# Prologue of a small transformer block: low-rank steps moved into the start's waits, the first batch's gathers and LoRA done in two pairs of chunks

## The chip, the cores and the metric

The kernel runs on one core of a Trainium2 chip. The metric is the device time of one execution in microseconds (us), lower is better. A core has TensorE (PE), VectorE (DVE), ScalarE (ACT), GpSimd (POOL) and SyncE (SP), each with an instruction queue of its own that runs in order. They are ordered against one another by semaphores alone: an instruction waits until a counter has reached a value, and raises another when it is done.

## The reference

Eight sequences of 512 tokens go through an embedding with a LoRA term, an attention with cosine and sine features, and a feed-forward product:

```python
h = W[x] + 2.0 * einsum('dr,rbs->bsd', lora_B, lora_A[:, x])      # W (50257, 256), rank 8
y = layernorm(h)
q, k = tanh(y @ W_Q) * pi/4, tanh(y @ W_K) * pi/4                   # 16 heads, one number each
V = y @ W_V                                                         # 16 heads of 64
# causal sums over cos(k) V and sin(k) V, weighted by cos(q), sin(q), over their denominators
# the sequences of 512 tokens are independent of one another
h = h + W_O heads
lowrank = up_aux @ (lora_up @ (lora_down @ down_aux))               # ranks 50, 4, 100
h = h + layernorm(h) @ W.T + b + layernorm(h) @ lowrank
```

The kernel adds the low-rank matrix (transposed) to the feed-forward weight once, and then has a single product.

## The kernel before

A batch is one sequence: 512 tokens as four chunks of 128, and two pairs of chunks. There are eight batches. The order on every engine is written out by hand in one function for each engine; `run(b, first, last)` is one batch, and in it work of the previous batch (`prev`: output projection, feed-forward) and of the next one (`nxt`: LoRA, statistics, turns, projections) lies between that of batch `b`. Ahead of batch 0 stands a prologue, and it is this and the first batch that the change touches. All PSUM banks are slices of one tensor `ps` with eight banks; a bank that is used for two things is guarded by semaphores.

Operands of the fp32r products are split into a rounded high part and the rest, a low part; ScalarE copies the high part (`y_hi`, `at_hi`, `wqkv_hi`), VectorE subtracts (`y_lo`, `at_lo`, `centred_lo`), and a product is three matmuls for each slab.

The prologue before, engine by engine:

- SP loads the indices, the LoRA weight, the four low-rank factors, waits until the four gathers of batch 0 have landed, and then loads the feed-forward weight (`raw_ff`), the bias and the 1 MB output weight (`raw_wo`). ScalarE's queue has issued the constants and the 1 MB weight of the projections (`wqkv`, kept in the tile `wts`).
- POOL copies the indices of a batch (`idx_cur`), checks that the copy is whole (`idx_seen`), and issues four indirect gathers (line 307), each of 128 rows of 264 numbers: 256 of the embedding and 8 of the LoRA factor. It does so for batch 0 and batch 1, then computes the standard deviations of batch 0.
- TensorE runs six warming matmuls, three column sums of the projection weight in thirds (`w_sums`), one warming matmul, the turn (transpose) of the LoRA columns (`turn_a`, line 417), a warming one, two LoRA products (`lora`), a warming one, the turns of both pairs (`turn_y`, line 449), a warming one, and then four projections (`qkv(b0, 0)` to `qkv(b0, 3)`), with a low-rank product behind the second, third and fourth. In `run` for batch 0 follow `turn_a` of batch 1, step 0 (a projection), the running sums (`k_sums`), `turn_k`, step 1, the column sums of the feed-forward weight (`ff_sums`), and so on to the attention weights.
- VectorE takes the mean off each third (`centre`), copies the LoRA columns four times (`a_copies`), subtracts a low part, stacks (`a_to_stack`), adds the LoRA product to both pairs (`add_lora`), takes the statistics of pair 0 (`norm_stats`), both low parts of y, the statistics of pair 1, two low parts of weights, and then waits for the third low-rank product to add it to the feed-forward weight. `centre_ff` in the first batch takes that weight's mean off.
- ScalarE builds four LoRA tiles, copies high parts in between, evicts the projections (`v_copy`) and the first two low-rank products.

Every matmul but the turns is recorded at line 377, every copy of ScalarE's at line 725, the stacks at 907; the tiles tell them apart. A projection is six fp32r matmuls of 352 columns. A matmul of fp32 operands is recorded as two instructions.

Of the kernel before, what the change touches and what calls it, by code (L numbers as in the profile page):

```python
# [21 lines left out]
ALU = mybir.AluOpType  # L22
ACT = mybir.ActivationFunctionType

P = 128
BATCHES = 8
C = 4
# [75 lines left out]
def tower(nc, idx, table, wqkv, wo, wff, ld_t, lu_t, da, ua_t, lb_t, bias, consts, out):  # L103
    with ExitStack() as ctx:
# [70 lines left out]
        low_ps = ps[:, 6, :]  # L175
# [12 lines left out]
        s_gather = [sem(f"gathered{i}") for i in range(2)]  # L188
        s_arep, s_atp, s_ahi, s_ast, s_lora, s_h1 = (
# [73 lines left out]
        @block.sync  # L263
        def _(sp):
            for i in range(2):
                sp.sem_inc(s_stored[i], 16)
            sp.dma_start(idx_sb[:, :], idx).then_inc(s_idx, 16)
            sp.dma_start(raw_lb, lb_t).then_inc(s_lb, 16)
            for dst, src in ((raw_ld, ld_t), (raw_da, da), (raw_lu, lu_t), (raw_ua, ua_t)):
                sp.dma_start(dst[0:src.shape[0], 0:src.shape[1]], src).then_inc(s_factors, 16)  # L270
            sp.wait_ge(s_gather[0], 16 * C)
            sp.dma_start(raw_ff, wff.rearrange("(k p) n -> p k n", p=P)).then_inc(s_ff, 16)
            sp.dma_start(bias_sb[:, :], bias.partition_broadcast(P)).then_inc(s_bias, 16)
            sp.dma_start(raw_wo, wo.rearrange("(k p) n -> p k n", p=P)).then_inc(s_wo, 16)

            def store(b):

                sp.wait_ge(s_out, added(b, 2))
                rows = out[bass.ds(b.times(T), T), :].rearrange("(c p) n -> p c n", p=P)
                sp.dma_start(rows, outb[:, b.parity, :, :]).then_inc(s_stored[b.parity], 16)  # L280

            def run(b, first, last):
                if not first:
                    store(b + -1)
            iterations(sp, run)
            e = Batch(BATCHES - 1)
            for part in range(3):
                sp.wait_ge(s_out, added(e, part + 1))
                c = tiles(e, part)
                rows = out[e.fixed * T + c.start * P:e.fixed * T + c.stop * P, :].rearrange("(c p) n -> p c n", p=P)  # L290
                sp.dma_start(rows, outb[:, e.parity, c, :]).then_inc(s_stored[e.parity], 16)
            for i in range(2):
                sp.wait_ge(s_stored[i], 16 * (BATCHES // 2 + 1 + 2 * i))
# [3 lines left out]
        def _(pool):  # L297
            def gather(b, fresh=False):
# [4 lines left out]
                pool.wait_ge(s_idxc, done(b, 1, 1))  # L303
# [38 lines left out]
            gather(b0, fresh=True)  # L342
# [32 lines left out]
        def _(pe):  # L375
# [12 lines left out]
            def low_rank(stage):  # L388

                if stage == 0:  # L390
                    pe.wait_ge(s_factors, 16 * FACTORS)
                    pe.wait_ge(s_ylo[0], 2)
                    mm(low_ps[0:4, 0:D], raw_ld[0:100, 0:4], raw_da[0:100, :], start=True, stop=True).then_inc(s_low, 1)
# [206 lines left out]
            for j in (2, 0, 1):  # L600
                w_sums(j)
            b0 = Batch(0)
            keep_warm(1)
            turn_a(b0)
            keep_warm(1)
            pe.wait_ge(s_lbs, 1)
            for pair in range(2):
                lora(b0, pair)
            keep_warm(1)
            turn_y(0, b0, 0)  # L610
            turn_y(0, b0, 1)
            keep_warm(1)
            for n in range(C):
                qkv(b0, n)
                if n > 0:
                    low_rank(n - 1)
# [31 lines left out]
            def run(b, first, last):  # L648
# [23 lines left out]
                if first:  # L672
                    ff_sums()
                if not last:
                    do_lora(nxt, 0)
                turn_q(b)
# [4 lines left out]
                step(4)  # L681
                weights(b, 0, 0)
# [40 lines left out]
        def _(act):  # L723
# [92 lines left out]
            centred_hi(1, 2)  # L816
            lora_tiles(2)
            lora_tiles(3).then_inc(s_lbs, 1)
            centred_hi(2, 0)
            hi_of_turned(misc[:, 0:P], (s_atp, 1), s_ahi, (s_lball, 1))  # L820
            centred_hi(3, 1)
            y_hi(0, y1_hi, b0, 0)
            y_hi(0, y1_hi, b0, 1)
            v_copy(b0, 0)
            v_copy(b0, 1)
            act.wait_ge(s_low, 1)
            copy(low1[0:4, :], low_ps[0:4, 0:D]).then_inc(s_lowc, 1)
            v_copy(b0, 2)
            act.wait_ge(s_low, 2)
            copy(low2[0:50, :], low_ps[0:50, 0:D]).then_inc(s_lowc, 1)  # L830
            v_copy(b0, 3)
# [70 lines left out]
        def _(dve):  # L902
# [6 lines left out]
            def a_copies(b):  # L909
                dve.wait_ge(s_gather[b.parity], done_parity(b, 16 * C, 16 * C))  # L910
# [163 lines left out]

            centre(1, 2)
            centre(2, 0)
            centre(3, 1)
            a_copies(b0)
            centred_lo(1, 2).then_inc(s_wdone, 1)
            a_to_stack(b0)  # L1080
            add_lora(b0, 0)
            add_lora(b0, 1)
            norm_stats(0, h1[:, 0, :, :], (s_h1, 1), b0, 0)
            y_lo(0, y1_hi, y1_lo, b0, 0)
            y_lo(0, y1_hi, y1_lo, b0, 1)
            norm_stats(0, h1[:, 0, :, :], (s_h1, 2), b0, 1)
            centred_lo(2, 0)
            centred_lo(3, 1).then_inc(s_wdone, 1)
            dve.wait_ge(s_ff, 16)
            dve.wait_ge(s_low, 3)  # L1090
            tt(raw_ff, raw_ff, low_pair, ALU.add).then_inc(s_wff, 1)

            def run(b, first, last):
# [20 lines left out]
                k_to_mix(b, first)  # L1114
                if not first:
                    sum_states(b)
# [4 lines left out]
                if first:  # L1121
                    centre_ff()
                else:
                    states_to_stack(b, first)
                mask(b, 0, 0)
                mask(b, 0, 1)
                if not first:
                    add_attention(prev, 0)
# [132 lines left out]
```

## Time and profile before

| | |
|---|---|
| median of 3 runs | 391.4 us (390.72 to 391.59) |
| the profiled execution | 392.14 us |
| its span, first to last instruction | 390.3 us |
| TensorE busy | 379.8 us, 97% |
| VectorE busy | 285.0 us, 73% |
| ScalarE busy | 193.8 us, 50% |
| GpSimd busy | 85.1 us, 22% |
| mean granted TensorE clock | 0.994 of full |

The busy time of TensorE counts an instruction from its start to its modelled end, and a busy engine may run at half its clock, so busy is not the same as fast. Times on the timeline are microseconds from the start of the span. In the timeline a merged row (x2, x8) stands for neighbouring instructions of one kind.

### The profile page before, as it was taken

The page shows a single profiled execution, that of the slowest core. Times are in us where ns is not written, and L with a number is a line of the kernel's source. Part 1 is how long each engine was busy: PE and PEld are TensorE (multiplying, and loading weights), DVE is VectorE, ACT ScalarE, POOL GpSimd, SP SyncE. Part 2 cuts the span into 40 slices and gives each one's busy share as a digit, 9 for nine tenths or more (in the row PEclk, how much of TensorE's full clock was granted, in tenths as well). Part 3 has the DMA queues.
Part 4 walks back from the last instruction along what each step waited for, and adds up shares of the span by engine and source line. Part 5 has one row for each costly group of instructions (what it writes and reads, how often), then busy time and mean ns, then how long its engine had stood idle before and what let it go on. Part 6 is the DMA issues. An engine that isn't in the chain of part 4 may idle for free.

```text
span 390.3 us, 8642 instructions
## 1 busy us (share of the span) xinstructions
PE 379.8 (97%) x3316; PEld 345.8 (89%) x3316; DVE 285.0 (73%) x577; ACT 193.8 (50%) x375; POOL 85.1 (22%) x136
## 2 busy tenths in 40 slices
PE   8889999999999999999999999999999999999996
PEld 5577888899989999899998999899998999988995
DVE  5838858788748886588848886587857887389674
ACT  3547665545546444465555455364544555463210
POOL 5600050004500071002700054001800004001322
PEclk9989999999999999999999999999999999999999
DMA  6700020001110020100210010100201000100011
GB/s 204 212 7 1 3 57 0 2 0 29 30 56 0 3 58 2 54 2 2 55 55 2 0 43 16 55 0 2 57 20 36 2 0 2 55 0 2 2 55 55
DMA packets 8273, 12.04 MB, mean 31 GB/s; under 512 B 1050, under 2 KB 6960, under 8 KB 8240
## 3 DMA queue, kind: packets, MB, share of 16 engines
q1 hardware_dynamic: 6288, 5.94, 4.6%
q0 software_dynamic: 1536, 4.33, 4.1%
q10 hardware_dynamic: 416, 1.28, 1.0%
q8 instruction: 26, 0.43, 0.5%
q14 instruction: 7, 0.06, 0.0%
HBM read 7.36 MB, written 4.19 MB: 30 GB/s over the span
## 4 chain that ended last, share of the span: by engine, by line
PE 90%; ACT 4%; DVE 3%; DMA 1%; issue 1%; ACTq 0%; DVEq 0%
PE ps L377 84%; PE ps L449 3%; PE ps L412 2%; DMA wts<-in_wqkv 1%; ACT k_group L725 1%; DVE wts L1006 1%; ACT q_group L725 1%; ACT wo_hi L725 0%; ACT st_hi L725 0%; DVE st L907 0%; PE ps L417 0%; DVE h L924 0%; ACT at_hi L725 0%; DVE y_lo L943 0%; DVE wts L1062 0%
## 5 line engine op out<-in xcount | busy, mean ns | idle before, releaser
L1006 DVE TENSOR_TENSOR wts<-ps,cst 128x512 f32<-128x512 f32 x128 | 84.1, 682 | 2.7 <-PE ps L377 2.5
L377 PE MATMUL ps<-wo_hi,at_hi 128*128 128x256 f32 x256 | 73.6, 287 | 0.0
L377 PE MATMUL ps<-wo_lo,at_hi 128*128 128x256 f32 x256 | 72.1, 282 | 0.0
L377 PE MATMUL ps<-wo_hi,at_lo 128*128 128x256 f32 x256 | 71.8, 280 | 0.0
L333 POOL TENSOR_TENSOR ln_ve<-ln_mv,cst 128x2 f32<-128x2 f32 (+1 forms) x33 | 7.0, 213 | 287.3 <-DVE ln_mv L936 265.9
L377 PE MATMUL ps<-wqkv_hi,y_hi 128*128 128x352 f32 x192 | 64.8, 337 | 0.6 <-DVE y_lo L943 0.6
L377 PE MATMUL ps<-wts,V 128*64 128x128 f32 x1024 | 63.0, 276 | 0.0
L377 PE MATMUL ps<-wqkv_lo,y_hi 128*128 128x352 f32 x192 | 62.2, 324 | 0.0
L377 PE MATMUL ps<-wqkv_hi,y_lo 128*128 128x352 f32 x192 | 62.0, 323 | 0.0
L1030 DVE TENSOR_TENSOR at_lo<-ps,at_hi 128x512 fp32r<-128x512 f32 x64 | 43.9, 686 | 23.8 <-ACT at_hi L725 23.5
L734 ACT ACTIVATE V<-ps,ln_rstd 128x352 f32<-128x352 f32 x64 | 35.4, 555 | 49.5 <-PE ps L377 49.5
L377 PEld LDWEIGHTS ps<-wts,V 128*64 128x64 f32 x1024 | 55.2, 137 | 4.7 <-issue 1.4
L725 ACT ACTIVATE at_hi<-ps 128x512 fp32r<-128x512 f32 x64 | 38.1, 599 | 40.2 <-PE ps L377 40.2
L377 PEld LDWEIGHTS ps<-wo_hi,at_hi 128*128 128x128 f32 x256 | 48.2, 188 | 3.3 <-issue 2.9
L377 PE MATMUL ps<-q_head,k_group 128*128 128x512 f32 x128 | 48.3, 418 | 2.3 <-DVE wts L1006 1.3
L377 PEld LDWEIGHTS ps<-wo_hi,at_lo 128*128 128x128 f32 x256 | 48.2, 188 | 1.0
L377 PEld LDWEIGHTS ps<-wo_lo,at_hi 128*128 128x128 f32 x256 | 48.2, 188 | 0.0
L377 PEld LDWEIGHTS ps<-wqkv_hi,y_hi 128*128 128x128 f32 x192 | 36.4, 190 | 3.7 <-issue 2.4
L377 PEld LDWEIGHTS ps<-wqkv_hi,y_lo 128*128 128x128 f32 x192 | 36.5, 190 | 2.2
L725 ACT ACTIVATE y_hi<-ps 128x512 fp32r<-128x512 f32 (+1 forms) x33 | 19.3, 585 | 36.0 <-PE ps L449 34.7
L377 PEld LDWEIGHTS ps<-wqkv_lo,y_hi 128*128 128x128 f32 x192 | 36.4, 189 | 0.0
L307 POOL DMA_INDIRECT emb<-in_table,idx_cur x32 | 31.3, 977 | 8.6 <-issue 8.5
(90 smaller groups left out, 602.3 us busy)
## 6 DMA issues: line engine op xcount, KB each, us to landing
out_h<-outb SPq DMA_DIRECT2D x7, 512.0 KB, 2.8
wts<-in_wqkv ACTq DMA_DIRECT2D x1, 1056.0 KB, 5.6
outb<-in_wo SPq DMA_DIRECT2D x1, 1024.0 KB, 8.5
emb<-in_table,idx_cur POOLq DMA_INDIRECT x32, 2.8
raw_ff<-in_wff SPq DMA_DIRECT2D x1, 256.0 KB, 2.8
out_h<-outb SPq DMA_DIRECT2D x1, 256.0 KB, 2.1
out_h<-outb SPq DMA_DIRECT2D x2, 128.0 KB, 1.7
cst<-in_consts ACTq DMA_DIRECT2D x1, 198.5 KB, 2.7
```

Of the source, the lines that this page charges most:

```text
L307: pool.indirect_dma_start(out=emb[:, b.parity, c, :], out_offset=None, in_=table, in_offset=bass.IndirectOffsetOnAxis(ap=idx_cur[:, b.pari ...
L333: nc.gpsimd.tensor_tensor(ln_ve[which][:, c], ln_mv[which][:, c, 1], cols[0], ALU.add).then_inc(s_ve[which], 1)
L377: return nc.tensor.matmul(*args, skip_group_check=True, **kw)
L412: last = nc.tensor.transpose(dst[:, c * P:(c + 1) * P], src(c), ident)
L449: last = nc.tensor.transpose(turned(which, b, pair)[:, j * P:(j + 1) * P], x[:, c.start + i, k * P:(k + 1) * P], ident)
L725: return nc.scalar.activation(dst, src, ACT.Copy)
L734: nc.scalar.activation(V[:, c, j * THIRD:(j + 1) * THIRD], src, ACT.Copy, scale=rstd)\
L1006: tt(wts[:, c % 2, g * HG:(g + 1) * HG, :], ps[:, 5 + n % 2, :].rearrange("p (h t) -> p h t", t=P), causal.unsqueeze(1).to_broadcast([P, H ...
L1030: tt(at_lo[:, i, c, :], heads_ps[:, i, :], at_hi[:, i, c, :].bitcast(F32), ALU.subtract)\
```

## The change

On POOL the copy and check of batch 0's indices go; the four gathers read the loaded indices, and two semaphores count them in pairs. VectorE copies, ScalarE rounds and TensorE turns the LoRA columns of pair 0 as soon as they are there (64 of the 128 stacked columns), the LoRA product of pair 0 uses these 64 rows alone, and a second pass turns and stacks all 128 for pair 1. Additions, statistics and turns follow by pairs. The low-rank products write bank 0 and not bank 6; the first two stand in the prologue ahead of the first projection, the third in batch 0 behind the LoRA product for batch 1. Three of the last four warming matmuls go. `ff_sums` moves behind step 4, `centre_ff` behind the first two masks, the third centring behind both low parts of y.

```diff
-        low_ps = ps[:, 6, :]
+        low_ps = ps[:, 0, :]
...
+        s_pair0, s_pair1 = sem("first_pair_gathered"), sem("second_pair_gathered")
...
-            sp.wait_ge(s_gather[0], 16 * C)
+            sp.wait_ge(s_pair0, 32)
+            sp.wait_ge(s_pair1, 32)
...
-            gather(b0, fresh=True)
+            for c in range(C):
+                pool.indirect_dma_start(
+                    out=emb[:, 0, c, :], out_offset=None, in_=table,
+                    in_offset=bass.IndirectOffsetOnAxis(ap=idx_sb[:, c:c + 1], axis=0),
+                ).then_inc(s_pair0 if c < 2 else s_pair1, 16)
...
-                    pe.wait_ge(s_ylo[0], 2)
+                    pe.wait_ge(s_wc, 2)
...
-            for j in (2, 0, 1):
-                w_sums(j)
+            def first_turn_a():
+
+                pe.wait_ge(s_arep0, 1)
+                nc.tensor.transpose(misc[0:2 * COPIES * R, 0:P], a_rep[:, 0:2 * COPIES * R], ident).then_inc(s_atp0, 1)
+
+            def second_turn_a():
+
+                pe.wait_ge(s_arep, 1)
+                nc.tensor.transpose(ps[:, 6, 0:P], a_rep[:, :], ident).then_inc(s_atp, 1)
+
+            def first_lora():
+
+                rows = slice(0, 2 * COPIES * R)
+                pe.wait_ge(s_lbs, 1)
+                pe.wait_ge(s_ast0, 1)
+                for i in range(2):
+                    last = mm(lora_ps(b0, 0)[:, i, :], a_stack[rows, :], lb_tiles[rows, i, :], start=(i == 0),
+                              stop=True)
+                last.then_inc(s_lora, 1)
+
             b0 = Batch(0)
+            w_sums(2)
+            w_sums(0)
+            first_turn_a()
+            w_sums(1)
+            first_lora()
+            low_rank(0)
+            second_turn_a()
+            turn_y(0, b0, 0)
+            lora(b0, 1)
+            low_rank(1)
             keep_warm(1)
-            turn_a(b0)
-            keep_warm(1)
-            pe.wait_ge(s_lbs, 1)
-            for pair in range(2):
-                lora(b0, pair)
-            keep_warm(1)
-            turn_y(0, b0, 0)
+            qkv(b0, 0)
             turn_y(0, b0, 1)
-            keep_warm(1)
-            for n in range(C):
+            for n in range(1, C):
                 qkv(b0, n)
-                if n > 0:
-                    low_rank(n - 1)
...
                 step(1)
-                if first:
-                    ff_sums()
                 if not last:
                     do_lora(nxt, 0)
+                if first:
+                    low_rank(2)
                 turn_q(b)
...
                 step(4)
+                if first:
+                    ff_sums()
                 weights(b, 0, 0)
...
-            centred_hi(1, 2)
             lora_tiles(2)
             lora_tiles(3).then_inc(s_lbs, 1)
+            centred_hi(1, 2)
+            act.wait_ge(s_atp0, 1)
+            copy(round_hi[0:2 * COPIES * R, 0:P], misc[0:2 * COPIES * R, 0:P]).then_inc(s_ahi0, 1)
             centred_hi(2, 0)
-            hi_of_turned(misc[:, 0:P], (s_atp, 1), s_ahi, (s_lball, 1))
-            centred_hi(3, 1)
-            y_hi(0, y1_hi, b0, 0)
-            y_hi(0, y1_hi, b0, 1)
-            v_copy(b0, 0)
-            v_copy(b0, 1)
             act.wait_ge(s_low, 1)
             copy(low1[0:4, :], low_ps[0:4, 0:D]).then_inc(s_lowc, 1)
-            v_copy(b0, 2)
+            hi_of_turned(ps[:, 6, 0:P], (s_atp, 1), s_ahi, (s_ast0, 1))
+            y_hi(0, y1_hi, b0, 0)
             act.wait_ge(s_low, 2)
             copy(low2[0:50, :], low_ps[0:50, 0:D]).then_inc(s_lowc, 1)
-            v_copy(b0, 3)
+            v_copy(b0, 0)
+            y_hi(0, y1_hi, b0, 1)
+            v_copy(b0, 1)
+            centred_hi(3, 1)
+            for n in range(2, C):
+                v_copy(b0, n)
...
+            def first_copies(pair):
+                dve.wait_ge(s_pair0 if pair == 0 else s_pair1, 32)
+                n = 2 * COPIES * R
+                nc.vector.tensor_copy(
+                    a_rep[:, pair * n:(pair + 1) * n].rearrange("p (c n r) -> p c n r", n=COPIES, r=R),
+                    emb[:, 0, 2 * pair:2 * pair + 2, D:ROW].unsqueeze(2).to_broadcast([P, 2, COPIES, R])).then_inc(
+                        s_arep0 if pair == 0 else s_arep, 1)
+
+            def first_stack():
+                rows = slice(0, 2 * COPIES * R)
+                dve.wait_ge(s_ahi0, 1)
+                stack(a_stack[rows, :], round_hi[rows, 0:P], misc[rows, 0:P], cst[rows, C_LO_K:C_LO_K + 1])\
+                    .then_inc(s_ast0, 1)
+
+            def second_stack():
+                dve.wait_ge(s_ahi, 1)
+                stack(a_stack[:, :], round_hi[:, 0:P], ps[:, 6, 0:P], lo_k).then_inc(s_ast, 1)
+
             centre(1, 2)
+            first_copies(0)
             centre(2, 0)
-            centre(3, 1)
-            a_copies(b0)
+            first_stack()
             centred_lo(1, 2).then_inc(s_wdone, 1)
-            a_to_stack(b0)
+            first_copies(1)
             add_lora(b0, 0)
-            add_lora(b0, 1)
+            second_stack()
             norm_stats(0, h1[:, 0, :, :], (s_h1, 1), b0, 0)
             y_lo(0, y1_hi, y1_lo, b0, 0)
+            add_lora(b0, 1)
+            norm_stats(0, h1[:, 0, :, :], (s_h1, 2), b0, 1)
             y_lo(0, y1_hi, y1_lo, b0, 1)
-            norm_stats(0, h1[:, 0, :, :], (s_h1, 2), b0, 1)
+            centre(3, 1)
             centred_lo(2, 0)
             centred_lo(3, 1).then_inc(s_wdone, 1)
-            dve.wait_ge(s_ff, 16)
-            dve.wait_ge(s_low, 3)
-            tt(raw_ff, raw_ff, low_pair, ALU.add).then_inc(s_wff, 1)
...
                 k_to_mix(b, first)
+                if first:
+                    dve.wait_ge(s_ff, 16)
+                    dve.wait_ge(s_low, 3)
+                    tt(raw_ff, raw_ff, low_pair, ALU.add).then_inc(s_wff, 1)
...
                 q_heads(b)
-                if first:
-                    centre_ff()
-                else:
+                if not first:
                     states_to_stack(b, first)
                 mask(b, 0, 0)
                 mask(b, 0, 1)
+                if first:
+                    centre_ff()
```

## Rows read from the trace of the kernel before

**Rows 1.** The page: span, and TensorE's share.

```profile
span 390.3 us, 8642 instructions
PE 379.8 (97%) x3316; PEld 345.8 (89%) x3316; DVE 285.0 (73%) x577; ACT 193.8 (50%) x375; POOL 85.1 (22%) x136
```

**Rows 2.** Waits of TensorE, whole span: us in total, times, longest.

```profile
PE ps L417 <- DVE a_rep L912: 1.7, 2, 1.0
...
PE ps L377 <- DVE wts L1006: 1.3, 2, 0.9
...
PE ps L377 <- ACT k_group L725: 0.9, 1, 0.9
```

**Rows 3.** Timeline, POOL in the prologue; issue list of the last gather alone (landing, us).

```profile
3.64 0.19 POOL L302 COPY idx_cur<-idx_sb 128x4 int32<-128x4 int32 x1 [2.60 <-DMA idx_sb<-in_idx]
...
4.28 1.18 POOL L307 DMA_INDIRECT emb<-in_table,idx_cur  x1 [0.18 <-issue]
...
8.29 0.94 POOL L307 DMA_INDIRECT emb<-in_table,idx_cur  x1 [0.30 <-issue]
...
13.69 0.95 POOL L307 DMA_INDIRECT emb<-in_table,idx_cur  x1 [0.30 <-issue]
...
emb<-in_table,idx_cur POOLq DMA_INDIRECT x1, 6.7
```

**Rows 4.** Timeline, 9 to 18 us: start, us, engine, line, operation, idle before it.

```profile
9.56 0.89 DVE L1062 SCALAR_TENSOR_TENSOR wts<-ps,wts 128x704 f32<-128x704 f32 x1 [0.29 <-PE ps L377]
...
11.55 0.22 DVE L912 COPY a_rep<-emb 128x128 f32<-128x128 f32 x1
...
12.50 0.35 DVE L907 SCALAR_TENSOR_TENSOR a_stack<-round_hi,cst,ps 128x128 fp32r<-128x128 f32 x1
...
13.50 1.28 DVE L924 TENSOR_TENSOR h<-emb,ps 128x512 f32<-128x512 f32 x2 [0.66 <-PE ps L377]
...
14.25 1.25 PE L449 MATMUL ps<-cst,h 128*128 128x128 f32 x8
14.71 0.74 DVE L931 BATCH_NORM_STATS2 ln<-h 128x6 f32<-128x256 f32 x2
...
14.94 1.19 ACT L725 ACTIVATE y_hi<-ps 128x512 fp32r<-128x512 f32 x2 [1.80 <-PE ps L449]
...
15.55 0.25 DVE L936 BATCH_NORM_AGGREGATE ln_mv<-ln 128x2 f32<-128x6 f32 x2
...
16.52 0.40 PE L377 MATMUL ps<-wqkv_hi,y_hi 128*128 128x352 f32 x1 [0.59 <-DVE y_lo L943]
...
17.90 1.66 DVE L1068 TENSOR_TENSOR wqkv_lo<-wts,wqkv_hi 128x704 fp32r<-128x704 f32 x2
```

**Rows 5.** Timeline, 18 to 27 us.

```profile
18.60 0.59 PE L377 MATMUL ps<-h 100*4 100x256 f32 x2
...
23.24 0.69 DVE L1091 TENSOR_TENSOR raw_ff<-raw_ff,ps 128x512 f32<-128x512 f32 x1 [3.68 <-PE ps L377]
...
24.12 0.48 PE L417 MATMUL ps<-cst,a_rep 128*128 128x128 f32 x1 [0.98 <-DVE a_rep L912]
...
26.15 1.49 PE L377 MATMUL ps<-fk,cst 128*128 128x128 f32 x8
```

**Rows 6.** Windows: stretch, length, busy time by engine, then PEclk, DMA share, GB/s.

```profile
23.50:24.00 0.50, 0.00 (x0) 0.00 (x0) 0.50 (x2) 0.00 (x0) 0.00 (x0) 0.80 0.00 0
...
24.50:25.00 0.50, 0.50 (x4) 0.50 (x4) 0.06 (x1) 0.37 (x2) 0.00 (x0) 0.50 0.00 0
...
27.00:27.50 0.50, 0.50 (x6) 0.50 (x5) 0.00 (x0) 0.00 (x0) 0.00 (x0) 0.78 0.00 0
...
33.50:34.70 1.20, 0.27 (x3) 0.05 (x1) 0.84 (x2) 1.16 (x3) 0.00 (x0) 1.00 0.00 0
```

**Rows 7.** Timeline: the third low-rank product, the column sums, the first attention weights.

```profile
22.00 1.13 PE L377 MATMUL ps<-h 50*128 50x256 f32 x4
...
28.91 1.02 PE L377 MATMUL ps<-raw_ff,cst 128*128 128x256 f32 x4
...
34.65 0.73 PE L377 MATMUL ps<-q_head,k_group 128*128 128x512 f32 x2 [0.93 <-ACT k_group L725]
```

More of the change, by code:

```diff
@@ L188, in tower @@
         s_gather = [sem(f"gathered{i}") for i in range(2)]
+        s_pair0, s_pair1 = sem("first_pair_gathered"), sem("second_pair_gathered")
+        s_arep0, s_atp0, s_ahi0, s_ast0 = (
+            sem(n) for n in ("first_a_rep", "first_a_turned", "first_a_hi", "first_a_stack"))
         s_arep, s_atp, s_ahi, s_ast, s_lora, s_h1 = (
@@ L302, in gather @@
                 nc.gpsimd.tensor_copy(idx_cur[:, b.parity, :], idx_sb[:, bass.ds(b.times(C), C)]).then_inc(s_idxc, 1)
-                pool.wait_ge(s_idxc, done(b, 1, 1))
+                pool.wait_ge(s_idxc, done(b, 1, 0))
                 nc.gpsimd.tensor_tensor(idx_seen[:, :], idx_cur[:, b.parity, :], idx_cur[:, b.parity, :], ALU.add)
@@ L909, in a_copies @@
             def a_copies(b):
-                dve.wait_ge(s_gather[b.parity], done_parity(b, 16 * C, 16 * C))
+                dve.wait_ge(s_gather[b.parity], done_parity(b, 16 * C, 16 * C * b.parity))
                 nc.vector.tensor_copy(
```

## The prediction, made before the changed kernel was run

> **What bounds the kernel now.** I read the page first, then TensorE's waits over the whole span, then the start of the run in order of time, and last the granted clock in short windows. The page shows TensorE busy for 379.8 of 390.3 us [rows 1]: this engine sets the end, and only what shortens its work, its waits or its half-speed stretches can move the time. The waits show how little there is to win by waiting less: 1.7 us in two places before the turn of the LoRA columns, 1.3 before attention weights, 0.9 for the key groups [rows 2], and 0.59 before the first projection [rows 4]. That list is too short a measure of the prologue, though. There TensorE is also kept busy by warming matmuls that compute nothing, and by low-rank products, and after its longest pause it runs slowly. The windows show the last: the clock is 0.80 in 23.5 to 24.0 us, 0.50 in 24.5 to 25.0 and 0.78 in 27.0 to 27.5 [rows 6]. Half is 1.2 GHz. So TensorE ran at half speed from about 23.8 to 27.2 us, some 3.2 us of them with work, which cost about 1.6. Before it fell came a projection, the third low-rank product, and then a pause of 0.98 us until the LoRA columns of batch 1 were copied [rows 5]. The yardstick is therefore when three fixed pieces of work start: the first projection at 16.52 us [rows 4], batch 1's turn of the LoRA columns at 24.12 and batch 0's running sums at 26.15 [rows 5].
>
> **The gathers.** The copy of the indices and its check go for batch 0, so the first gather issues when the copy did, at 3.64 us and not at 4.28; the others follow by the spacing of before, (8.29 - 4.28)/3 = 1.34 us [rows 3]. The second issues at 5.0 and lands, if it takes 3 us, at about 8; it is first wanted at 9.3. All four land some 0.6 us sooner, and SP's transfers behind them (the feed-forward weight, the bias, the 1 MB output weight) go out as much sooner. The gathers of batch 1 follow on POOL 0.6 us earlier too. The last of them is slow, 6.7 us from its issue at 13.69 [rows 3], since it shares the engines with the output weight. That is 20.4 us, in the new kernel about 19.8, and it will be wanted at 20.9. The cover is thin, 1 us: beyond it each microsecond late is one of TensorE.
>
> **To the first projection.** VectorE's chain decides here. Before, it runs through three centrings, the copy of the LoRA columns (11.55), a low part, the stack (12.50), two additions of LoRA (1.28 us), the statistics of a pair (0.74 and 0.25) and the low part of y [rows 4]. After the change it runs from the end of the second centring, which stays where it is, 9.56 + 0.89 = 10.45: stack of pair 0, 0.35; low part of a third, 1.66/2 = 0.83; copy of pair 1, 0.22; one addition of LoRA, 1.28/2 = 0.64; whole stack 0.35; statistics 0.74 + 0.25; and some 0.1 of handing over. That is 13.95 us. ScalarE's high part of y is ready by then (addition done at 12.5, turns of one pair 0.65, a copy 1.19/2 = 0.6 [rows 4], together 13.75 or a little more). The low part of y takes 0.65, as the addition of the same shape does: 14.6, and the first projection starts at about 14.8, 1.7 us sooner. TensorE has time for its new work under this chain: the first two low-rank products (0.59 us each at most [rows 5]) lie where warming matmuls and waits were, one ahead of the second turn, one behind the second LoRA product. They cost nothing as long as VectorE's chain is the later one; without that cover they cost 1.2.
>
> **From there to the turn for batch 1.** Before, two projections and a low-rank product fill 16.52 to 18.60 and a little more, so a projection is about 1.05. After: the first ends at 15.85, and the turns of pair 1 take 0.65 (eight turns took 1.25 [rows 4]), to 16.5. ScalarE, held some 0.3 by the eviction of projection 0, makes the high part by 17.4, and VectorE the low part by 18.1. The second projection is done by 17.5, so here is a new wait of some 0.7 us, on the low part of y for pair 1. Projections 2 and 3 run from 18.2 to 20.3. In that time VectorE does the third centring (0.89), two low parts (1.66) and the copy for batch 1 (0.22): 18.1 + 2.77 = 20.9. So the turn starts at about 20.95, behind a second wait of 0.65 us. Before it was 24.12: 3.2 us sooner. Part of that is the third low-rank product, which no longer stands before this turn, with the addition to the feed-forward weight (0.69 us [rows 5]) that VectorE did ahead of the copy.
>
> **The clock.** Between that turn and the running sums lay one projection, 26.15 - 24.12 = 2.0 us, all at half speed. At 2.4 GHz the same stretch is 1.2 us, so the sums start at 22.15; the sums and what follows them to 27.2 us give the other 0.8. Together 1.6.
>
> **Behind it.** The third low-rank product takes the place of the column sums of the feed-forward weight: each is four fp32 instructions of 256 columns, 1.13 us on the timeline for the one and 1.02 for the other [rows 7], so I take 0.1 for the exchange (nothing to 0.15). The column sums now stand behind step 4, where TensorE waits 0.93 us for ScalarE's key groups [rows 7]. That wait covers them but for 0.05; without cover they cost 1.0. VectorE now waits for the third product between the key mix and the LoRA addition, and adds, 0.69. Queued behind it are that addition, the query mix and the query heads, for which TensorE waits before the attention weights; they have slack, since the key groups come last. The centring of the feed-forward weight (about 0.69 too, the same shape) moves behind the first two masks, and there VectorE is close to the edge: queued behind it are masks, the state sums and a low part of y, and of the 1.3 us that TensorE waits for masks 0.9 is one wait and 0.4 another [rows 2], the latter some 4 us behind this place. Bounds nothing and 0.7; I take the middle, 0.35, since it is in this queue that a wait is already open.
>
> **The sum:** 3.2 + 1.6 - 0.1 - 0.05 - 0.35 = 4.3 us, less 0.3 to 0.5 for hand-overs that I took at their shortest and for the first gathers, which now take more of the engines while the input weight is still landing. About 3.8 us. Against the profiled execution, 392.14 us (the span of 390.3 and 1.8 around it), that is 388.3; the median of the runs is 391.4, 0.7 lower, and from it I get 387.6.
>
> **The clock as a rival.** The change takes three of four warming matmuls away ahead of the first projection, puts low-rank products there, and adds two waits of 0.7 us around 18 and 20.5. If the clock falls once more in this region, it takes back the 1.6 us that I booked, less 0.2 where slow work ends in a wait anyway: gain 2.4, 389.0 us. For it: such a mixture of low-rank product and pause of under 1 us preceded the fall in the old trace [rows 5, 6]. Against it: the equal pause before the attention weights left the clock at 1.00 [rows 6]. The Trainium skill, page "TensorE: Matmul & The Clock Gate", section "What's actually happening", has the slow clock as the default state, which activity lifts; by that rule a sparser prologue is a danger, and the fall in the row agrees with it.
>
> **The other rivals.** *The gathers of batch 1 are late:* the output weight's transfer starts sooner and pushes the last gather to 23.3, 10 us from its issue and not 6.7; that is 2.4 past the cover, the gain is 1.4, and the time 390.0 us. Against it: both move by the same 0.6. *Nothing that can be measured:* late gathers, and the slow clock in the wait for them as before; 391.4. *Slower:* the clock falls at 13 us, before the first projection, and stays at half until the sums. Of the 9.15 us from there to 22.15 TensorE works 7.8, which take 7.8 more; the waits swallow 1.4 of it, 6.4 are lost against 3.8 won, and the time is 394.0. It decides when half speed lasts for more than 7.6 us, at 0.5 us lost for each; the only fall seen lasted 3.4.
>
> **How the numbers follow.** Clock kept, as summed: 0.45, 386.5 to 388.4 by its own bounds (the centring nothing or 0.7, hand-overs nothing or 0.8). Clock falls once: 0.33, 388.4 to 389.6. Late gathers: 0.11. Nothing: 0.06. Slower: 0.05. The range 386.4 to 390.2 holds the first two and most of the third. Within 0.2% (0.8 us, what a measurement of this kernel can tell from none) is the fourth, so faster 0.89, same 0.06, slower 0.05.
>
> **What would show it.** The first gather at 3.65 us and the first projection near 14.8 (a start after 15.5 means that VectorE's chain is longer than I have it, or that the low-rank products stick out); a wait on the low part of y before the third projection; the turn for batch 1 at 21; the running sums at 22, with a clock of 1.00 throughout 11 to 28 us; the column sums in place of the 0.93 us before the attention weights; the masks behind the centring some 0.7 us later against their neighbours. What would make it wrong is a clock of 0.50 in any window between 11 and 26 us, or a copy for batch 1 that is released by a transfer.

## The result

| | before | changed |
|---|---|---|
| median | 391.06 us (4 runs, 390.72 to 391.59) | 387.91 us (4 runs, 387.71 to 388.06) |
| profiled execution | 392.14 us | 388.04 us |
| its span | 390.3 us | 386.2 us |
| mean granted clock | 0.994 | 0.998 |
| TensorE busy | 379.8 us | 377.4 us |

The median of before is 391.06 us here and not the 391.4 of the table ahead of the prediction, since a fourth run stands beside the three. The ratio of the times is 0.9919, with a 95% interval of 0.9904 to 0.9934. The forecast was 387.6 us, within 386.4 to 390.2.

One thing has to be known to read the times. The profiled execution of before is of a rarer sort: of 41 executions of that kernel, run beside the experiments below, 12 have a mean granted clock of 0.994 or 0.993, as it has, with a median of 392.25 us, and the other 29 have a higher clock, with a median of 390.80 us. I call the latter plain. Differences below are between medians of plain executions that ran side by side on one chip. Plain executions of before still lie between 390.6 and 391.7 us, so a difference of a few tenths says little by itself.

The page of the changed kernel, against [rows 1]:

```profile
span 386.2 us, 8637 instructions
PE 377.4 (98%) x3311; PEld 343.6 (89%) x3311; DVE 285.2 (74%) x579; ACT 194.0 (50%) x376; POOL 84.6 (22%) x134
```

TensorE's waits over the whole span of the changed kernel, against [rows 2]. Us in total, times, longest:

```profile
PE ps L385 <- DVE y_lo L974: 1.7, 2, 0.9
PE ps L385 <- DVE wts L1037: 1.3, 2, 0.9
...
PE ps L425 <- DVE a_rep L943: 0.5, 1, 0.5
```

The same view of before has, for the low parts of y:

```profile
PE ps L377 <- DVE y_lo L943: 1.5, 2, 0.9
```

The wait for the key groups is gone, and that for the copied LoRA columns has shrunk from 1.7 us in two places to 0.5 in one. There are two waits for a low part of y in both kernels: one of 0.9 us behind 300 us, which stayed, and in the prologue one of 0.59 us before the first projection, in whose place there is now one of 0.76 before the third. The timeline shows it; it answers to [rows 3, 4, 5, 7]:

```profile
3.91 1.17 POOL L347 DMA_INDIRECT emb<-in_table,idx_sb  x1 [2.87 <-DMA idx_sb<-in_idx]
...
9.86 0.89 DVE L1093 SCALAR_TENSOR_TENSOR wts<-ps,wts 128x704 f32<-128x704 f32 x1 [0.17 <-PE ps L385]
...
10.78 1.85 POOL L311 DMA_INDIRECT emb<-in_table,idx_cur  x1 [0.30 <-issue]
...
14.07 0.66 DVE L974 TENSOR_TENSOR y_lo<-ps,y_hi 128x512 fp32r<-128x512 f32 x1
...
14.18 0.95 POOL L311 DMA_INDIRECT emb<-in_table,idx_cur  x1 [0.30 <-issue]
...
14.19 0.70 PE L385 MATMUL ps<-warm 128*128 128x256 f32 x2
...
14.88 0.40 PE L385 MATMUL ps<-wqkv_hi,y_hi 128*128 128x352 f32 x1
...
17.49 0.69 DVE L974 TENSOR_TENSOR y_lo<-ps,y_hi 128x512 fp32r<-128x512 f32 x1 [1.03 <-ACT y_hi L754]
...
18.24 0.43 PE L385 MATMUL ps<-wqkv_hi,y_hi 128*128 128x352 f32 x1 [0.76 <-DVE y_lo L974]
...
20.93 0.33 PE L425 MATMUL ps<-cst,a_rep 128*128 128x128 f32 x1 [0.49 <-DVE a_rep L943]
...
22.07 1.02 PE L385 MATMUL ps<-fk,cst 128*128 128x128 f32 x8
...
24.69 1.13 PE L385 MATMUL ps<-h 50*128 50x256 f32 x4
...
29.34 1.02 PE L385 MATMUL ps<-raw_ff,cst 128*128 128x256 f32 x4
...
30.44 0.73 PE L385 MATMUL ps<-q_head,k_group 128*128 128x512 f32 x2
```

The reader is to compare four starts with before: first projection 14.88 against 16.52, batch 1's turn of the LoRA columns 20.93 against 24.12, running sums 22.07 against 26.15, attention weights 30.44 against 34.65 us. From the last one on, both kernels take the same: 386.2 - 30.44 = 355.8 and 390.3 - 34.65 = 355.7 us. So everything was won in the first 31 us. All these starts carry the scatter of one transfer, that of the input weight: the first column sum of the prologue, which waits for it, starts between 6.79 and 7.22 us in the twelve profiles, at 6.91 in before and 7.22 in this one.

Windows of the changed kernel, against [rows 6]; the clock is the third number from the end:

```profile
11.00:14.00 3.00, 2.89 (x14) 1.40 (x13) 2.60 (x7) 1.71 (x4) 2.57 (x2) 1.00 0.76 181
14.00:18.00 4.00, 3.48 (x20) 2.62 (x18) 2.83 (x9) 2.05 (x6) 2.79 (x5) 1.00 0.93 253
...
20.00:22.00 2.00, 1.50 (x10) 1.15 (x8) 1.23 (x4) 1.82 (x8) 0.00 (x0) 1.00 0.00 0
22.00:24.00 2.00, 2.00 (x18) 1.99 (x17) 1.15 (x4) 1.22 (x4) 0.00 (x0) 1.00 0.03 8
24.00:26.00 2.00, 2.00 (x12) 1.48 (x11) 1.79 (x5) 0.75 (x2) 0.00 (x0) 1.00 0.00 0
```

The clock stayed at 2.4 GHz in the sparser prologue and through the place where it had fallen before.

### The profile page after: what moved, and what is told of

It is laid out like the page before. It is cut to its first block, busy times and chain, and to the rows that moved or that the text cites. A ratio compares the mean times of both kernels' runs of the same rounds, so it can differ in the third digit from the quotient of the medians.

```text
span 386.2 us, 8637 instructions
## 1 busy us (share of the span) xinstructions
PE 377.4 (98%) x3311; PEld 343.6 (89%) x3311; DVE 285.2 (74%) x579; ACT 194.0 (50%) x376; POOL 84.6 (22%) x134
## 4 chain that ended last, share of the span: by engine, by line
PE 87%; ACT 4%; POOL 2%; DVE 2%; issue 2%; DMA 1%; DVEq 0%; ACTq 0%; SPq 0%
PE ps L385 82%; PE ps L457 3%; PE ps L420 2%; ACT k_group L754 1%; POOL emb L347 1%; POOL emb L311 1%; DMA idx_sb<-in_idx 1%; DVE wts L1037 1%; ACT q_group L754 1%; ACT wo_hi L754 0%; ACT st_hi L754 0%; DVE st L938 0%; ACT y_hi L754 0%; PE ps L425 0%; DVE y_lo L974 0%
## 5 line engine op out<-in xcount | busy, mean ns | idle before, releaser
L974 DVE TENSOR_TENSOR y_lo<-ps,y_hi 128x512 fp32r<-128x512 f32 (+1 forms) x33 | 22.0, 667 | 14.2 <-ACT y_hi L754 14.1
```

The lines of the kernel that those rows point to most:

```text
L974: tt(lo[:, :, t], turned_part(which, b, pair, c), hi[:, :, t].bitcast(F32), ALU.subtract).then_inc(s_ylo[which], 1)
```

## The experiments

The last column is against the plain executions of before beside them: 391.08 us for e1 to e4, 390.77 for e5 to e8, 390.88 for e9 and e10. The changed kernel itself ran again only beside e6 to e8, so the other kernels are compared with it through this column.

| kernel | median of plain executions | against before |
|---|---|---|
| changed kernel (e5) | 387.88 us | -2.9 |
| e1, indices copied first | 388.09 | -3.0 |
| e2, warming matmuls in the pause | 390.80 | -0.3 |
| e3, low-rank part alone | 388.32 | -2.8 |
| e4, pairs alone | 390.34 | -0.7 |
| e6, third product in a wait | 387.44 | -3.3 |
| e7, third centring and gathers early | 387.67 | -3.1 |
| e8, e6 and e7 together | 387.19 | -3.6 |
| e9, e1 with the output weight later | 387.90 | -3.0 |
| e10, centring doubled | 388.64 | -2.2 |

**e2: what the pause does to the clock.** On the kernel before:

```diff
                 if n > 0:
                     low_rank(n - 1)
+            keep_warm(2)
```

> The kernel before with two warming matmuls (0.85 us of dense work on a bank nobody uses then) in the pause of about 1 us ahead of batch 1's turn of the LoRA columns; nothing else changed. Theory A (the pause after low-rank work lets the clock fall, and that costs 1.6 us): clock 1.00 throughout 23 to 28 us, running sums about 1 us sooner, the kernel 1.4 to 1.6 us faster than before. Rival B (the fall has an earlier cause, as the stretch with low-rank products): clock still 0.5 at 24 to 27 us, time as before.

Theory A has the profile right and the time wrong. In the profiled execution the clock was 1.00 and the running sums started 0.90 us sooner:

```profile
24.11 0.33 PE L417 MATMUL ps<-cst,a_rep 128*128 128x128 f32 x1
...
25.25 1.02 PE L377 MATMUL ps<-fk,cst 128*128 128x128 f32 x8
...
33.30 0.73 PE L377 MATMUL ps<-q_head,k_group 128*128 128x512 f32 x2 [0.90 <-ACT k_group L726]
```

The turn starts as in the profile of before (24.12), so up to there the two are twins, and the attention weights start at 33.30 us instead of 34.65: half clock costs 1.35 us in that execution of before. But the time is 390.8 us against 391.1, ratio 0.9999 (0.9980 to 1.0018): a normal execution of the kernel before has nothing to win there. The 12 of 41 executions with the same mean clock take 392.25 - 390.80 = 1.45 us longer, close to these 1.35. That they have the fall in the same place is inferred from clock and time, as only one of them was profiled. Of the 11 executions with warming matmuls none had 0.994, but one, at 0.995, took 394.18 us; that the warming matmuls prevent the fall is therefore not shown.

**e4: the pairs alone.** On the changed kernel (the low-rank products go back to bank 6 and behind the projections, and the rest of that part with them):

```diff
             w_sums(1)
             first_lora()
-            low_rank(0)
+            keep_warm(1)
             second_turn_a()
             turn_y(0, b0, 0)
             lora(b0, 1)
-            low_rank(1)
-            keep_warm(1)
+            keep_warm(2)
             qkv(b0, 0)
             turn_y(0, b0, 1)
             for n in range(1, C):
                 qkv(b0, n)
+                low_rank(n - 1)
```

> The changed kernel with the low-rank part undone: products in bank 6 behind projections 1, 2 and 3, addition, sums and centring of the feed-forward weight at their old places, warming matmuls in the prologue where the first two products stood; the gathers, LoRA, statistics and turns stay in pairs. Theory A: first projection at 14.9 us, but turn of batch 1 at about 23.4 us, the clock possibly falling there as before: 0.7 to 1.0 us faster than before. Rival B (the parts add): 1.7 us faster.

By the medians it is 0.7 us faster than before (ratio 0.9983, 0.9967 to 0.9999), and 0.5 faster than e2 beside it. Its profile shows less. The first projection starts at 15.12 us, 1.4 sooner than before, and 1.3 of it is gone by the turn for batch 1, which starts at 24.04; the attention weights start at 33.23, only 0.07 sooner than in e2. What the medians have beyond 0.1 us no profile explains, and it may be scatter. The rows show where it goes, and show the clock too:

```profile
15.12 0.40 PE L385 MATMUL ps<-wqkv_hi,y_hi 128*128 128x352 f32 x1 [0.31 <-DVE y_lo L972]
...
18.42 0.59 PE L385 MATMUL ps<-h 100*4 100x256 f32 x2 [0.70 <-DVE y_lo L972]
...
24.04 0.33 PE L425 MATMUL ps<-cst,a_rep 128*128 128x128 f32 x1 [0.99 <-DVE a_rep L941]
...
25.18 1.02 PE L385 MATMUL ps<-fk,cst 128*128 128x128 f32 x8
...
33.23 0.74 PE L385 MATMUL ps<-q_head,k_group 128*128 128x512 f32 x2 [0.90 <-ACT k_group L752]
```

```profile
23.00:24.00 1.00, 0.06 (x1) 0.00 (x0) 0.82 (x2) 0.00 (x0) 0.00 (x0) 1.00 0.00 0
24.00:25.00 1.00, 0.96 (x6) 0.96 (x7) 0.28 (x1) 0.59 (x4) 0.00 (x0) 1.00 0.00 0
```

This is the same pause as in the profile of before, 0.99 us behind the same low-rank product, and the clock stayed at 1.00. 2 of its 11 executions had 0.994, at 392.1 us. So the pause does not bring the fall about each time, and whether it has to do with it at all is not shown.

**e3: the low-rank part alone.** On the kernel before (with bank 0, the wait on `s_wc`, `ff_sums`, `centre_ff` and the addition to `raw_ff` as in the change):

```diff
             turn_a(b0)
-            keep_warm(1)
+            low_rank(0)
             pe.wait_ge(s_lbs, 1)
             for pair in range(2):
                 lora(b0, pair)
-            keep_warm(1)
+            low_rank(1)
             turn_y(0, b0, 0)
...
             for n in range(C):
                 qkv(b0, n)
-                if n > 0:
-                    low_rank(n - 1)
```

> The kernel before with the low-rank part of the change alone: low-rank products in bank 0, the first two in place of two warming matmuls ahead of the first projection, the third behind the LoRA product for batch 1, the addition to the feed-forward weight, its sums and its centring moved as in the change. Gathers, LoRA, statistics and turns stay in one piece. Theory A (what counts is when batch 1's turn and the running sums start, and the pairs only help the first projection): first projection at 16.5 us as before, four projections in a row to 20.7, turn at about 20.8, clock kept, 3.5 to 4.1 us faster than before, so as fast as the whole change. Rival B (the two parts add, as my sum had them with 1.7 us from the pairs): 2.2 to 2.6 us faster than before.

It is 2.8 us faster than before (ratio 0.9921, 0.9898 to 0.9943). The size lies between the two, near rival B's 2.6, and the interval (2.2 to 4.0 us) decides nothing. What speaks for theory A is the profile, which has the starts that it named, and e4, where the pairs are not worth rival B's 1.7 us. Theory A's 3.5 to 4.1 was too large by the clock's share. The low-rank part is nearly the whole gain: the attention weights start at 30.48 us, 2.82 sooner than in e2, against 2.86 in the changed kernel. The rows show why the pairs add so little to it:

```profile
16.47 0.40 PE L377 MATMUL ps<-wqkv_hi,y_hi 128*128 128x352 f32 x1 [0.59 <-DVE y_lo L941]
...
20.56 0.27 PE L417 MATMUL ps<-cst,a_rep 128*128 128x128 f32 x1
...
21.02 0.40 PE L377 MATMUL ps<-wqkv_hi,y_hi 128*128 128x352 f32 x1 [0.19 <-ACT th L738]
...
22.07 1.08 PE L377 MATMUL ps<-fk,cst 128*128 128x128 f32 x8
...
30.48 0.73 PE L377 MATMUL ps<-q_head,k_group 128*128 128x512 f32 x2
```

The running sums start at 22.07 us, where the whole change has them, though the first projection is 1.6 us later. That the two agree to the hundredth is chance: the first column sum starts at 6.87 here and at 7.22 there, and in the second profile of the changed kernel (e5) at 6.88, with the running sums at 21.86. Counted from the first column sum, the running sums come after 15.2 us here and after 14.85 and 14.98 in the changed kernel, so the pairs are worth 0.2 to 0.35 us on top of the low-rank part. Here four projections follow one another without a gap, 4.1 us. In the changed kernel the same four take from 14.88 to 20.4, 5.5 us, since the turns of pair 1 (about 0.6) and the wait for its low part (0.76) stand between them.

**e1 and e9: the gathers.** On the changed kernel, and e9 on top of e1:

```diff
+            nc.gpsimd.tensor_copy(idx_cur[:, 0, :], idx_sb[:, 0:C]).then_inc(s_idxc, 1)
+            pool.wait_ge(s_idxc, 1)
+            nc.gpsimd.tensor_tensor(idx_seen[:, :], idx_cur[:, 0, :], idx_cur[:, 0, :], ALU.add)
             for c in range(C):
...
-                    in_offset=bass.IndirectOffsetOnAxis(ap=idx_sb[:, c:c + 1], axis=0),
+                    in_offset=bass.IndirectOffsetOnAxis(ap=idx_cur[:, 0, c:c + 1], axis=0),
```

```diff
             sp.dma_start(raw_ff, ...
+            sp.wait_ge(s_gather[1], 16 * C)
             sp.dma_start(bias_sb[:, :], ...
```

> The changed kernel with one thing back: batch 0's indices are copied and checked before its four gathers, which then issue some 0.65 us later (the two pair semaphores stay). Theory A (the early gathers hold up the input weight's transfer): the first column sum starts at 6.9 us instead of 7.22, all of the prologue follows 0.3 us sooner, because the pair is wanted only at about 9.2 and is there by 8.9, and the kernel is 0.3 us faster than the changed one. Rival B (the 0.3 us are chance of the transfer): the sums start at 7.2 still, and the time is that of the changed kernel, or up to 0.3 us more if the gather of batch 1 lands after 20.7.

> The kernel with batch 0's indices copied first (gathers 0.3 to 0.6 us later than in the changed one), and in addition SP's bias and output weight sent only when batch 1's gathers have landed. Theory A (the 0.4 us that VectorE waited there for batch 1's last gather came from sharing the engines with the output weight): no wait of VectorE on a gather, the last gather lands in about 3 us from its issue and not in 7, turn for batch 1 at 20.7 to 20.9 us instead of 21.37, 0.3 to 0.4 us faster than with the copy first alone. Rival B (the gather is late for its own late issue): it still lands after 20.5 us, time unchanged.

Theory A of e1 fell. The first column sum starts at 7.01 us in it and at 7.22 in the changed kernel, but at 6.88 in the changed kernel's second profile (e5). VectorE's first centring, which follows the first column sum, starts at 8.61 us in it and at 8.68 in the changed kernel. Over all profiles it starts at 8.25 to 8.61 us in the five kernels with the late gathers (mean 8.38) and at 8.33 to 8.68 in the seven with the early ones (mean 8.46). The 0.3 us between before (8.37) and changed are the scatter of the input weight's transfer. The time of e1 is that of the changed kernel. But the profile of e1 has what I had put down as thin cover. VectorE's waits in it between 17 and 24 us, and TensorE's turn for batch 1:

```profile
DVE a_rep L946 <- DMA emb<-in_table,idx_cur: 0.4, 1, 0.4
```

```profile
21.37 0.33 PE L428 MATMUL ps<-cst,a_rep 128*128 128x128 f32 x1 [1.02 <-DVE a_rep L946]
```

The last gather landed 7.0 us after its issue at 14.11. With the bias and the output weight behind the gathers (e9) it took 2.8 us, VectorE's wait is gone, and the turn comes 2.69 us behind the third projection, as in the changed kernel, where e1 has 3.21. So it is these transfers of SP that make the gather slow, which is the mechanism of theory A of e9. Its 0.3 to 0.4 us of time do not show: both kernels are 3.0 us below before.

**e10: the centring of the feed-forward weight.** On the changed kernel, into a tile that nothing reads:

```diff
                 if first:
+                    dve.wait_ge(s_ffsum, 1)
+                    nc.vector.scalar_tensor_tensor(spare, ps[:, 0, 0:D].unsqueeze(1).to_broadcast([P, KD, D]), -1.0 / D,
+                                                   raw_ff, ALU.mult, ALU.add)
                     centre_ff()
```

> The changed kernel with the centring of the feed-forward weight done twice behind the first two masks, the first time into a spare tile that nothing reads, so VectorE has another 0.68 us there. Theory A (the first 0.68 us are swallowed by slack behind it, which is why they cost nothing): little slack is left, so 0.3 to 0.6 us slower than the changed kernel, as a longer wait of TensorE for a mask near 41 us. Rival B (nothing there is near the path): same as the changed kernel within 0.1 us.

It loses 0.7 us against the changed kernel, and its profile has 386.5 - 30.12 = 356.4 us from the attention weights on, where the changed kernel has 355.8. A second centring is nearly all on the path; the first one was swallowed. In the changed kernel the two masks behind it start only 3.6 us sooner than before, not 4.2, but the low part of y behind them starts at 37.56 against 41.77 us, the whole 4.2 sooner: before, VectorE stood idle 0.52 us there for ScalarE's high part, and that idle time took the centring in. With two of them a wait appears that the changed kernel doesn't have:

```profile
36.89 1.97 PE L386 MATMUL ps<-wts,V 128*64 128x128 f32 x32 [0.51 <-DVE st_mask L1044]
```

It is not where I expected it: the wait for a mask near 41 us is 0.41 in both kernels; the states' mask holds TensorE at 36.89.

**e6, e7, e8: filling the new waits.** On the changed kernel; e5 is that kernel once more, beside them.

```diff
             for n in range(1, C):
                 qkv(b0, n)
+                if n == 1:
+                    low_rank(2)
...
-                if first:
-                    low_rank(2)
                 turn_q(b)
```

```diff
+            centre(3, 1)
             y_lo(0, y1_hi, y1_lo, b0, 1)
-            centre(3, 1)
...
+            sp.wait_ge(s_gather[1], 16 * C)
             sp.dma_start(bias_sb[:, :], ...
```

> The changed kernel itself, as a yardstick beside the next three. 387.7 to 388.3 us by every theory.

> The changed kernel with the third low-rank product moved from batch 0 into the prologue's wait of 0.76 us on the low part of y for pair 1 (behind the second projection). Theory A (a low-rank product costs what sticks out of the wait that covers it, and the third one costs about 0.3 us where it stands): the third projection starts about 0.1 us later, turn of the queries about 0.5 us sooner, 0.3 to 0.6 us faster than the changed kernel. Rival B (the prologue's second half is set by VectorE and ScalarE alone, and what TensorE does in batch 0 ahead of the key groups is covered by them): same as the changed kernel within 0.15 us.

> The changed kernel with the third centring ahead of the low part of y for pair 1, in VectorE's idle time of 1.0 us, and with SP's bias and output weight sent only when batch 1's gathers have landed. Theory A (after 18 us VectorE's queue and the landing of batch 1's gathers hold the turn for batch 1): last gather landed by 17.5 us, turn at 20.4 to 20.5 instead of 20.93, running sums 0.4 to 0.5 us sooner, 0.3 to 0.5 us faster than the changed kernel. Rival B (the output weight sent later is late for ScalarE's copy of it, or the features hold the sums anyway): no gain, or a wait on the output weight ahead of 52 us.

> Both edits of the two kernels before it. Theory A: the gains add, 0.7 to 1.0 us faster than the changed kernel, about 387.0 us. Rival B: both shorten the same path only once, 0.3 to 0.5 us faster.

e6 is 0.4 us faster than the changed kernel: theory A, a product costs what sticks out of its wait. The third projection starts at 18.22 us against 18.04 in e5, 0.2 later. The turn of the queries starts at 24.94 us, and now waits for VectorE:

```profile
24.94 0.66 PE L420 MATMUL ps<-cst,q_rep 128*128 128x128 f32 x4 [0.40 <-DVE q_rep L1000]
```

against 25.53 in e5. e7 makes two edits at once. It brings the turn for batch 1 from 20.73 us in e5 to 20.25 and its last gather down in 2.8 us, but the time gains 0.2 only: the running sums start at 21.76 us against 21.86, held by something else:

```profile
20.25 0.27 PE L426 MATMUL ps<-cst,a_rep 128*128 128x128 f32 x1
...
21.76 1.08 PE L386 MATMUL ps<-fk,cst 128*128 128x128 f32 x8 [0.22 <-ACT fk L779]
```

These are the features, which ScalarE can compute only when it has evicted the fourth projection; rival B named this hold, though the gain is not nothing as it said. e8 has both, 387.19 us, ratio to before 0.9900 (0.9879 to 0.9921): 0.7 us faster than the changed kernel beside it, the lower end of theory A, and faster than both the kernel before and the changed one.

## Why the prediction came out right, and where it didn't

**Gathers.** Forecast 3.64 us for the first issue, measured 3.91. This is not only scatter of the index transfer: in the seven profiles where the gather comes first behind it, it starts at 3.71 to 3.91 us, in the five where the copy does, that starts at 3.56 to 3.70. The four gathers of batch 0 kept the spacing. Those of batch 1 did not: one issue took 1.85 us where before had none above 1.18, so the last one issued at 14.18, 0.5 us later than before and not 0.6 sooner. What held it the runs don't show. It took 6.0 us and landed at 20.2 us, wanted at 20.65; I had 19.8 and 20.9. The cover was 0.5 us, not 1, and in e1 it was gone, for 0.4 us.

**To the first projection.** Forecast 14.8, measured 14.88. The chain on VectorE has the steps that I added up. It began 0.3 us late, as the second centring started at 9.86 and not at 9.56, and ran as much shorter, so that the time came out is in part luck. The cover for the two low-rank products is used up: TensorE comes from its warming matmul (14.19, 0.70 us) straight to the projection, 0.15 us behind the end of the low part of y at 14.73, and no wait of VectorE's stands before it. What they cost is between nothing and 0.1 us.

**To the turn for batch 1.** Forecast 20.95 with waits of 0.7 and 0.65 us, measured 20.93 with 0.76 and 0.49. The 3.2 us held. I had read two projections and a low-rank product into 16.52 to 18.60 us; it is two projections alone, which leaves the 1.05 for one as it is. What I had not seen is where the 3.2 come from: I told them as 1.7 us from the pairs and the rest from the products. At the attention weights, against e2, e3 has 2.8 us and e4 0.1, of 2.9 together. The pairs' gain is spent between the projections.

**The clock.** This is the step that failed. I booked 1.6 us for it. The running sums did start 4.1 us sooner in the profile, as forecast, and where the fall occurs it costs 1.35 to 1.45 us. But it is no property of the kernel before in most of its executions, as their mean clock has it, and so not in the difference of the medians. Then I took 0.7 us off to get from the profiled time to the median of before, as if the profiled execution were long all over; its excess is this very fall. So the term was partly taken back by luck.

**Behind it.** The exchange of the low-rank product for the column sums, with the sums put into the old wait, cost 0.3 us and not 0.15: from running sums to attention weights there are 8.37 us in the changed kernel and 33.30 - 25.25 = 8.05 in e2, the old order at full clock. I had compared the durations, 1.13 and 1.02, while what counts is how soon the next instruction starts: 1.06 us behind the low-rank product (24.69 to 25.75), 0.67 behind the column sums (28.91 to 29.58 in before). The centring was to cost 0.35 and cost about nothing (355.8 against 355.7 us behind the weights); e10 shows that the next 0.68 us there cost 0.6 to 0.7. The wait of 0.4 us for a mask that I had put 4 us behind it stands 8 us behind it (40.61 us), and hardly changed (0.41 us, 0.36 before).

**The sum, put right.** 3.2 - 0.3 = 2.9 us, from 390.8 us in plain executions: 387.9, as measured. The profiles say the same without the fall: 33.30 us in e2 less 30.44 is 2.86. My 3.8 us stand against 4.1 between the two profiled executions, and 3.15 between the medians. That 387.6 came so near is luck: 1.6 us for the clock and 0.15 missing for the exchange made it too fast, 0.35 for the centring, 0.4 for hand-overs and 0.65 for the base (391.4 and not 390.8) made it too slow, and 0.3 us are left.

**The rival of the clock.** The Trainium skill, page "TensorE: Matmul & The Clock Gate", section "What's actually happening", lets activity lift a clock that is low by default. In the profile the sparser prologue kept 1.00. Of nine executions of the changed kernel one had 0.994, at 389.73 us, 1.85 above the plain ones; so this rival is real, as a chance of an execution. With the six kernels that only add an edit to the changed one or take the copy back in (e1, e6 to e10), 3 of 41 had 0.994, against 12 of 41 of before; a fourth, of e7, had 0.995 and took 390.30 us. So the fall looks rarer behind the change, over several kernels and chips and not in one comparison. Where in these kernels it falls is open, as no profile shows such an execution.

## What to carry to other kernels

- One profiled execution can show an event that most executions don't have. Before a slow stretch is booked as a gain, compare the profiled time with the median: 392.14 against 391.4 us said it here.
- Starting a chain earlier is worth only what arrives at the next fixed point. Follow both parts of a change to the same later instruction; here the pairs brought the first projection 1.4 us forward and the attention weights 0.1, and 2.8 us came from work taken off the path and put under waits.
- After such a change look at the new waits. The third product, moved into the wait that the change itself had opened, gave 0.4 us more.

## What the runs showed of the hardware

- In the profiled execution of before the granted clock falls to 1.2 GHz for some 3 us, which costs 1.35 us against e2. 12 of 41 executions of the same program have its mean clock, 0.994 or 0.993, and take 1.45 us more than the others. An equal pause of 0.99 us behind an equal low-rank product kept 2.4 GHz in e4's profile.
- An indirect gather of 128 rows, the last of four, took 2.8 us from issue to landing with SP's bias and output weight held back (e7, e9), and 6.0 to 7.0 us beside them, when the 1 MB output weight had been issued some 2 us earlier.
